# Macaron block on eight cores: one-column root steps as tensor_scalar with pointers, first centring on ScalarE, gating and first denominators in PSUM

### Which function is being tuned?

```python
def _L0_ffn_ref(x, ...):
    h = rmsnorm(x, ln1_w)                      # root of a mean square for each token
    ...                                        # q, k, v, causal softmax, wo
    x = x + ao
    h = rmsnorm(x, ln2_w)
    probs = softmax(h @ gate_w.T)
    topv, topi = jax.lax.top_k(probs, 6)       # weights of the six, normed to a sum of 1
    hh = silu(g) * u
    return x + routed + shared

def _L0_attn_ref(x, W_qkv, W_out):             # linear attention, phi(x) = elu(x) + 1
    k_cumsum, kv_cumsum = cumsum(k), cumsum(k * v)
    out = q * kv_cumsum / (q * k_cumsum + EPS)
    return out @ W_out.T * HD ** (-0.5)

x = x + 0.5 * _L0_ffn_ref(_layernorm(x), ...)
x = x + _L0_attn_ref(_layernorm(x), ...)
x = x + 0.5 * _L0_ffn_ref(_layernorm(x), ...)
```

### Which lines change?

The root steps on VectorE are issued as `tensor_scalar` with one-column operands as scalar pointers (GpSimd already did so). At the start, VectorE computes only `shift` = -mean x scale, and ScalarE centres both tiles (Identity with scale and bias); the second tile of `X` is loaded from ScalarE's queue instead of the queue of the weights. The two scratch arrays of the gating (`without`, `chosen`) move from SBUF into a free half of a PSUM bank, and so does the denominator of tile 0 in the linear attention. In `attention_norm` the root of the layer norm no longer runs beside the root of both norms: its first four steps come behind `Z`, the other three after `v_low(1, 1, 0)`.

```diff
+        def g_below(t): return g_den if t else k_sum_bank(0)
...
+        def gating_bank(L): return bank[7 - L]
...
-            for t in range(TILES):
-                sp.dma_start(cols(X, t), x_in[:, t, :]).then_inc(ld_x[t], 16)
+            sp.dma_start(cols(X, 0), x_in[:, 0, :]).then_inc(ld_x[0], 16)
...
+            act.dma_start(cols(X, 1), x_in[:, 1, :]).then_inc(ld_x[1], 16)
             for dst, src in ((ident, ident_in), (lnw, ln_in)):
...
+            for t in range(TILES):
+                act.wait_ge(centre_ready, t + 1)
+                nc.scalar.activation(cols(Z, t), cols(X, t), ACT.Identity, scale=scales[:, t:t + 1],
+                                     bias=shift[:, t:t + 1]).then_inc(z_ready, 1)
             hT_high(0, 0)
...
-                for number, step in enumerate(rsqrt_steps(v, v.scalar_tensor_tensor)):
+                for number, step in enumerate(rsqrt_steps(v, v.tensor_scalar)):
                     each(number, step)
...
+                rest3 = gating_bank(L)[:, D:D + TILES * (E + FILL)].rearrange("p (n e) -> p n e", e=E + FILL)
+                chosen = gating_bank(L)[:, D + P:D + P + TILES * E]
...
-                rsqrt(both_norms(t), layer_norm(t))
+                rsqrt(both_norms(t))
                 centred(Z, t, scales[:, t:t + 1]).then_inc(z_ready, 1)
+                rsqrt(layer_norm(t), steps=range(4))
...
-                den = wrote(v.tensor_tensor(g_den, q, k_sum_bank(t), ALU.mult))
+                den = wrote(v.tensor_tensor(g_below(t), q, k_sum_bank(t), ALU.mult))
...
-                link(v.tensor_scalar(g_den, g_den, GLA_EPS, None, ALU.add))
+                link(v.tensor_scalar(g_below(t), g_below(t), GLA_EPS, None, ALU.add))
...
-                    v.tensor_tensor(g_num[:, o], g_num[:, o], g_den[:, o], ALU.mult).then_inc(go_ready, 1)
+                    v.tensor_tensor(g_num[:, o], g_num[:, o], g_below(t)[:, o], ALU.mult).then_inc(go_ready, 1)
...
             for t in range(TILES):
-                centred(Z, t, scales[:, t:t + 1]).then_inc(z_ready, 1)
+                v.tensor_scalar(shift[:, t:t + 1], mv3[:, t, 0:1], scales[:, t:t + 1], -1.0, ALU.mult, ALU.mult)\
+                    .then_inc(centre_ready, 1)
...
                     v_low(1, 1, 0)
+                    rsqrt(layer_norm(1), steps=range(4, 7))
```

More of the change, by code:

```diff
@@ L200, in program @@
         ss, rstd, half_rstd, g_rstd = (sb(n, TILES) for n in ("ss", "rstd", "half_rstd", "g_rstd"))
-        up_scale = sb("up_scale", TILES)
+        up_scale, shift = sb("up_scale", TILES), sb("shift", TILES)
         scales = sb("scales", 2 * TILES)
@@ L207, in program @@
         FILL = 8 - TOPK
-        prob, without = sb("prob", TILES * (E + FILL)), sb("without", TILES * (E + FILL))
-        prob3, rest3 = (a[:, :].rearrange("p (n e) -> p n e", e=E + FILL) for a in (prob, without))
-        chosen, cw = sb("chosen", TILES * E), sb("cw", TILES * E)
+        prob = sb("prob", TILES * (E + FILL))
+        prob3 = prob[:, :].rearrange("p (n e) -> p n e", e=E + FILL)
+        cw = sb("cw", TILES * E)
         mx, sm, rs = (sb(n, TILES) for n in ("mx", "sm", "rs"))
@@ L277, in program @@
         zeroed = sem("zeroed")
+        centre_ready = sem("centre_ready")
         past_stats, pool_step, z_past_ready = sem("past_stats"), sem("pool_step"), sem("z_past_ready")
@@ L930, in gla_fraction @@
                 dve.wait_ge(dve_step, den)
-                link(v.tensor_scalar(g_den, g_den, GLA_EPS, None, ALU.add))
+                link(v.tensor_scalar(g_below(t), g_below(t), GLA_EPS, None, ALU.add))
             def gla_reciprocal(t, c):
                 o = slice(P * c, P * c + P)
-                return wrote(v.reciprocal(g_den[:, o], g_den[:, o]))
+                return wrote(v.reciprocal(g_below(t)[:, o], g_below(t)[:, o]))
             def gla_quotient(t, last):
@@ L957, in _ @@
                 dve.wait_ge(ld_x[t], 16)
-            statistics(range(TILES))
+                last = v.bn_stats(stats3[:, t, :], cols(X, t))
+            link(last)
+            for t in range(TILES):
+                last = v.bn_aggr(mv3[:, t, :], stats3[:, t, :])
+            link(last)
             rsqrt(*(both_norms(t) for t in range(TILES)))
             for t in range(TILES):
-                centred(Z, t, scales[:, t:t + 1]).then_inc(z_ready, 1)
+                v.tensor_scalar(shift[:, t:t + 1], mv3[:, t, 0:1], scales[:, t:t + 1], -1.0, ALU.mult, ALU.mult)\
+                    .then_inc(centre_ready, 1)
             dve.wait_ge(ld_first, 16 * 2)
```

### What did one profiled run look like?

The page is one execution under the profiler, slowest core; times in us unless marked ns, Lnnn a source line. Parts: engine busy times, 40 slices in busy tenths (PEclk is TensorE's granted clock), DMA queues, the critical chain, the costliest instruction groups (busy, mean ns, idle before and its releaser), DMA issues.

```text
span 280.5 us, 5602 instructions; the slowest of 8 cores (273.9 to 280.5 us)
## 1 busy us (share of the span) xinstructions
PE 261.8 (93%) x1865; PEld 239.2 (85%) x1865; DVE 211.1 (75%) x702; ACT 157.2 (56%) x403; POOL 170.9 (61%) x144
## 2 busy tenths in 40 slices
PE   8599999999998977999999989999999999979995
PEld 2398899999996766999999966588999998669995
DVE  3878888787876799555567988759888888589543
ACT  2339768787773453666545733236666775435451
POOL 0647799999945338697633744021999994146460
PEclk9689999999999979799999999999999999997999
DMA  5634565656663045445532360000445556033200
GB/s 121 199 76 126 148 188 156 187 176 186 179 174 112 2 112 152 147 140 165 150 82 68 114 153 0 2 6 32 120 147 157 171 164 185 4 112 112 58 0 19
DMA packets 16155, 32.29 MB, mean 115 GB/s; under 512 B 2048, under 2 KB 2816, under 8 KB 16128
## 3 DMA queue, kind: packets, MB, share of 16 engines
q1 hardware_dynamic: 15408, 31.53, 39.3%
q10 hardware_dynamic: 720, 0.41, 0.6%
HBM read 31.80 MB, written 0.13 MB: 114 GB/s over the span
## 4 chain that ended last, share of the span: by engine, by line
PE 54%; DVE 30%; ACT 7%; issue 3%; POOL 3%; DMA 2%; SPq 0%; DVEq 0%; ACTq 0%
PE bank L1044 35%; PE bank L1189 4%; ACT bank L509 4%; PE bank L1145 3%; PE bank L1084 3%; DVE QK L715 3%; DVE work L750 3%; PE bank L1255 2%; DVE bank L733 2%; DVE rt L367 2%; DVE work L831 2%; PE bank L1156 2%; DVE Vl L704 2%; DVE Cl L768 2%; PE bank L1061 1%
## 5 line engine op out<-in xcount | busy, mean ns | idle before, releaser
L422 POOL TENSOR_TENSOR ring_l<-raw,ring_h 128x512 fp32r<-128x512 f32 (+1 forms) x82 | 114.8, 1414 | 67.2 <-ACT ring_h L480 65.6
L480 ACT ACTIVATE ring_h<-raw 128x512 fp32r<-128x512 f32 (+1 forms) x67 | 45.0, 690 | 1.4 <-DMA raw<-att_dram 1.4
L1044 PE MATMUL bank<-ring_h,hT 128*128 128x256 f32 (+1 forms) x200 | 36.3, 304 | 0.0
L509 ACT ACTIVATE bank<-bank,nmax 128x256 f32<-128x256 f32 (+1 forms) x48 | 19.7, 410 | 25.2 <-DVE nmax L733 25.2
L824 DVE SCALAR_TENSOR_TENSOR work<-work,bank 128x192 f32<-128x192 f32 (+2 forms) x54 | 15.7, 333 | 23.3 <-ACT work L564 23.2
L422 POOL TENSOR_TENSOR kept_l<-raw,kept_h 128x768 fp32r<-128x768 f32 (+2 forms) x18 | 29.4, 1642 | 3.5 <-ACT kept_h L480 2.8
L1044 PEld LDWEIGHTS bank<-ring_h,hT 128*128 128x128 f32 x200 | 30.8, 192 | 0.0
L1044 PE MATMUL bank<-kept_h,hT 128*128 128x384 f32 (+2 forms) x144 | 29.4, 327 | 0.0
L1044 PE MATMUL bank<-hT,ring_h 128*128 128x256 f32 x192 | 28.9, 288 | 0.0
L1084 PE MATMUL bank<-zeros 128*128 128x512 bf16 x85 | 25.3, 430 | 1.2 <-DVE zeros L954 1.2
L1044 PEld LDWEIGHTS bank<-hT,ring_h 128*128 128x128 f32 x192 | 25.9, 196 | 0.0
(11 more groups left out here) (159 smaller groups left out, 630.3 us busy)
## 6 DMA issues: line engine op xcount, KB each, us to landing
raw<-att_dram SPq DMA_DIRECT2D x68, 256.0 KB, 2.8
raw<-gu_dram SPq DMA_DIRECT2D x18, 384.0 KB, 3.4
raw<-dn_dram SPq DMA_DIRECT2D x10, 384.0 KB, 3.5
raw<-gu_dram SPq DMA_DIRECT2D x4, 256.0 KB, 2.9
raw<-gu_dram SPq DMA_DIRECT2D x2, 352.0 KB, 3.9
raw<-dn_dram SPq DMA_DIRECT2D x2, 256.0 KB, 2.8
X<-x_dram SPq DMA_DIRECT2D x2, 128.0 KB, 3.2
mask<-mask_dram ACTq DMA_DIRECT2D x1, 192.0 KB, 6.8
```

The source lines that it names most:

```text
L422: nc.gpsimd.tensor_tensor(lo, raw_place(n), hi.bitcast(F32), ALU.subtract)\
L480: nc.scalar.activation(place(piece)[0], raw_place(n), ACT.Copy).then_inc(act_rounded, 1)
L509: last = nc.scalar.activation(score_bank(g)[:, a:b], score_bank(g)[:, a:b], ACT.Exp, bias=nmax[:, q:q + 1], scale=-1.0, accum_out=rsum[:, ...
L1044: last = nc.tensor.matmul(o, a, b, start=start and n == 0, stop=stop and n == len(hi + lo) - 1, skip_group_check=not (start and stop))
```

### What were the times without the change?

| | |
|---|---|
| time, median of 3 runs | 282.24 us (280.98 to 282.77) |
| profiled execution | 282.54 us, span of its slowest core 280.5 us |
| spans of the eight cores | 273.9 to 280.5 us |
| TensorE busy | 261.8 us (93%) |
| VectorE busy | 211.1 us (75%) |
| ScalarE busy | 157.2 us (56%) |
| GpSimd busy | 170.9 us (61%) |
| chain that ended last, by engine | PE 54%, DVE 30%, ACT 7%, issue 3%, POOL 3%, DMA 2% |
| slices with a granted TensorE clock under nine tenths | 7.0 to 21.0, 98.2 to 105.2, 112.2 to 119.2 and 252.5 to 259.5 us |

### What was expected?

TensorE carries most of the chain but waits for VectorE, which GpSimd holds up. Terms: 2.3 + 4.2 + 1.5 + 2.6 + 0.9 - 0.5 = 11.0 us, from 282.24 to about 271.5; range 267.5 to 276.0 (8 in 10).

### Did it help?

New time over old: 0.9608, so faster.

The changed kernel takes 270.47 us (median of 4 runs, 270.04 to 272.75) where the kernel before took 282.24 us beside it; the ratio is 0.9608, 95% interval 0.953 to 0.9685. That is faster, by 11 to 12 us.

The account below looks back on a forecast made before the run.

Parts of the forecast that it names:

- Steps held by GpSimd, and freed by their operands: VectorE during GpSimd's subtractions: one-column pointer steps should not wait; root steps 0.1 to 0.2 us, gating steps near 0.2.
- The waits: TensorE's waits for VectorE should go: 2.08 and 2.10 us in feed-forward 0, 1.86 in feed-forward 1.
- the clock behind them: Slow products at lower clock behind TensorE's waits: 1.5 us saved in feed-forward 0, perhaps 0.7 in feed-forward 1.
- The quotient: TensorE's further wait of 0.91 us for the first quotient, in the linear attention, goes as well.
- The split norm: Four root steps put ahead of v_low delay TensorE by about 0.5 us at 183 us.
- The start: Free root steps and ScalarE's centrings end by about 8.4 us, not 10.78; about 2.3 saved, weight work shifts along.
- The rival in which one-column steps with pointers still wait for GpSimd: VectorE's steps stay held, weights come no earlier, TensorE waits for them; ends near 283 us; no separate chance given.

### Why was the prediction right, and where a term was not?

**The main cause.** The change gains because VectorE's small steps behind each attention part no longer wait for GpSimd, so that TensorE no longer waits for VectorE; in feed-forward 0 its clock no longer falls behind these waits either. With the root steps and the gating's scratch arrays put back, and everything else left as changed, the kernel took 1.0028 times the time of the kernel before (0.9989 to 1.0068): these two parts are the whole net gain. With only the root steps put back, feed-forward 0 and 1 took 3.17 and 2.97 us more than in the changed kernel; with only the gating's arrays back in SBUF 4.14 and 1.05.

**Steps held by GpSimd, and freed by their operands: right.** The prediction took it that one-column `tensor_scalar` steps with pointers, and gating steps that read PSUM, run through while GpSimd subtracts. In the trace after, a pair of root steps takes 0.33 to 0.45 us beside a running subtraction (1.86 before), and the two products for `cw` 0.49 us (3.51 before). What frees a one-column step is that only one tensor input is left in SBUF, not its name: `scalar_tensor_tensor` steps with one of their two tensor inputs moved to PSUM took 0.28 to 0.35 us a pair, and the feed-forward parts 47.91 and 33.05 us, as with the change. The Trainium skill, page "SBUF — State Buffer", section "Who interferes with whom", says that a VectorE instruction with two inputs in SBUF contends with a GpSimd instruction that reads SBUF, and that the ports they share are an exclusive lock. The trace agrees: a held pair took 1.85 us, its first step up to the end of the GpSimd instruction, and with one SBUF input 0.28.

**The waits: right; the clock behind them: too small in feed-forward 0, and not the cause in feed-forward 1.** The prediction counted the three waits of TensorE (2.08, 2.10 and 1.86 us) in full and 1.5 and 0.7 us for slow products behind them, 5.7 us for feed-forward 0 and 2.6 for feed-forward 1. The stretches became 6.63 and 3.80 us shorter, medians over the cores. Less the waits, 2.45 and 1.94 us are left where 1.5 and 0.7 were counted.

In feed-forward 0 the clock is a good part of it. With the gating's arrays back in SBUF, the one core whose clock stayed at full took 50.60 us, the two with 3.4 us at half 51.83 and 52.15, and the one with 6.8 us at half 53.22: 1.2 to 1.6 us for 3.4 us at half. In the kernel before, five cores had 3.4 us at half there and three 6.8, the slowest among them; on it the second slow window alone held 21 products that took 4.71 us against 3.15 for 21 alike later, which the prediction did not add up. That all of the 2.45 us is clock was not isolated.

In feed-forward 1 it was not the clock. On two of the eight cores of the kernel before the clock stayed at full behind the wait, and the stretch took 36.86 and 36.87 us, as on the six with 3.4 us at half (36.85 to 36.86); with root steps and gating both put back, the clock stayed at full there on all eight cores, and it took 36.86 to 36.88. What the prediction left out there is the held gating product `cw`; with only the gating's arrays back in SBUF the stretch took 1.05 us more, at full clock on all four cores read. On such a core of the kernel before (core 2: timeline, and the window):

```profile
248.13 0.55 PE L1255 MATMUL bank<-ident,work 128*128 128x128 f32 x3 [1.90 <-DVE work L831]
...
249.59 1.81 DVE L870 TENSOR_SCALAR cw<-chosen,rs,up_scale 128x16 f32<-128x16 f32 x1
...
252.05 0.62 PE L1044 MATMUL bank<-kept_h,PT 128*128 128x256 f32 x3 [0.56 <-DVE PT L839]
...
253.35 0.55 PE L1255 MATMUL bank<-ident,work 128*128 128x128 f32 x3 [0.68 <-DVE work L831]
```

```profile
248.00:254.00 6.00, 4.62 (x29) 4.21 (x30) 5.45 (x19) 3.17 (x7) 3.61 (x2) 1.00 0.35 111
```

With the clock at full, TensorE waits 0.56 and 0.68 us more for VectorE, which comes late from `cw`; with the clock low it arrives later itself. With only the root steps put back and `cw` free, the clock does cost there: 35.4 us at full, 36.7 with 3.4 us at half.

**The quotient: right.** 0.91 us was counted for the denominator in PSUM, and the stretch between the two expert sums became 1.07 us shorter, as in all kernels that kept this part; the part alone was not undone.

**The split norm: right sign, reason partly missed.** Half a microsecond was counted for the four steps put ahead of `v_low`. TensorE waits 0.92 us there (timeline after):

```profile
175.22 0.42 DVE L711 TENSOR_TENSOR Vl<-bank,Vh 128x256 fp32r<-128x256 f32 x1
...
175.79 0.47 PE L1060 MATMUL bank<-ring_l,hT 128*128 128x256 f32 x2 [0.92 <-DVE Vl L711]
```

and the stretch is 0.77 us longer (76.00 against 75.23). With `scalar_tensor_tensor` put back and the split order kept it is 75.44, so about 0.2 us is the order. The other 0.56 is the new form of the steps, which the prediction did not price: where GpSimd is idle, a one-column square takes 0.27 us as `tensor_scalar` with pointers and 0.22 as `scalar_tensor_tensor`, the steps behind it 0.21 and 0.16.

**The start: this step failed.** The prediction gave 2.3 us to free root steps and ScalarE's centring, and had the work on weights shift along. Measured, attention 0 ends at the same time, 89.84 us against 89.87 in the median. Two things were wrong. First, the 2.3 us were read from the slowest core alone, where both a root step and the centrings happened to run into GpSimd; its transposes ended at 11.53 us, the median of the eight cores at 9.85, the earliest at 7.62. Second, the prediction put the arrival of `lnw` at nothing: moving a tile of `X` to ScalarE's queue put `lnw` behind it and behind the first weights, so that on the slowest core it landed 7.05 us after its issue and not 3.5, and ScalarE, which has a step on `lnw` ahead of the centring, could not centre before. The median core ended its transposes at 9.78 us, 0.07 us earlier than before. With the loads put back, this end came to 8.62 us.

Whether that would have shortened the kernel stays open. With the loads put back the span was 0.961 of that of the kernel before, and the changed kernel's ratio of times, 0.9608, has an interval of 0.8% to either side, about 2 us. Two kernels with the changed loads on the same four cores as that run (the gating back in SBUF; the steps with inputs in PSUM) ended their transposes at 9.09 and 9.23 us and attention 0 at 88.11 and 88.55, against 8.62 and 88.17 with the loads put back. But the end does hang on the start: over the 40 cores that are read here of all seven kernels, a core whose transposes ended 1 us later than its kernel's mean ended attention 0 1.07 us later (correlation 0.71). On the slowest core after, the chain of waits starts with `lnw` and runs on through the weights up to 57 us (start us, duration us, what):

```profile
1.63 7.05 DMA lnw<-ln_dram
...
20.96 2.55 POOL ring_l L424 x2
23.52 4.30 DMA raw<-att_dram
...
39.59 3.94 DMA raw<-att_dram
...
53.39 3.99 DMA raw<-att_dram
57.40 0.63 ACT ring_h L482
```

The weight load at 23.52 us starts where the subtraction ahead of it ends (20.96 + 2.55), so a later start shifts this stream too.

**The sum.** The forecast stretches were 2.3 + 5.7 + 0.9 - 0.5 + 2.6 = 11.0 us; the measured ones 0.03 + 6.63 + 1.07 - 0.77 + 3.80 = 10.76. (From 282.24 us that sum leads to 271.2, not 271.5.) That the time came out near the forecast, at 270.47, is in part luck: a start that brought nothing and feed-forward parts that gave back 2.1 us more than counted offset each other. The rival in which one-column steps with pointers still wait for GpSimd did not occur.

### What carries over to other kernels?

Where GpSimd streams through SBUF all along, one-column VectorE steps on the critical path are to be given one tensor input in SBUF at most: a pointer scalar or a PSUM scratch in place of the second one turned steps of 1.8 us into steps of 0.2. That is not enough for wider steps: the `tensor_scalar` for `cw`, 16 columns with its single tensor input in SBUF, took 1.75 us and was freed by moving that input to PSUM. A pause of TensorE is to be priced with the slow products behind it, but only where TensorE sets the pace: 3.4 us at half clock cost 1.2 to 1.6 us in feed-forward 0, and nothing in feed-forward 1 as long as VectorE came late from `cw` anyway. A saving at the start is to be read on all cores, and the order of small loads in a queue looked at before work is hung on them.

### What did the runs show of the hardware?

A `tensor_scalar` on two columns in SBUF is held where one on one column is not. In the kernel after, behind the first norm (two columns) and the second (one column):

```profile
96.38 0.53 DVE L815 TENSOR_SCALAR rstd<-half_rstd 128x2 f32<-128x2 f32 x1
```

```profile
236.64 3.64 POOL L424 TENSOR_TENSOR ring_l<-raw,ring_h 128x768 fp32r<-128x768 f32 x2 [10.28 <-ACT ring_h L482]
...
237.84 0.15 DVE L815 TENSOR_SCALAR rstd<-half_rstd 128x1 f32<-128x1 f32 x1
237.92 0.57 DVE L816 SCALAR_TENSOR_TENSOR up_scale<-half_rstd 128x1 f32<-128x1 f32 x1
```

The two-column step ended at 96.91 us, where GpSimd, busy from 95.06 with two subtractions of about 1.82 us, went from the first (to 96.88) to the second; the one-column step took 0.15 us in the middle of a subtraction, and the `scalar_tensor_tensor` behind it, with two SBUF inputs, waited until 238.49. The Trainium skill, page "VectorE: DVE Perf Modes", section "Mode 2×_2P — use both read ports for one tensor", says that a `tensor_scalar` in SBUF can use both read ports, as an instruction with two tensor inputs does, if its outermost dimension that is not of size one is even, or odd and equal in source and destination. The trace agrees for 2 columns (0.53 us) and, in the kernel before, 16 columns (1.75 us each), and for one column, which has no such dimension (0.15 us).
